# Memory normalisers in the last pair of heads, and half of the down weights' pieces inside a reordered down projection

### Which function is being tuned?

```python
# attention, 16 heads of 128, D = 2048, S = 2048, M = 4 memories
q = x @ w_q.T; k = x @ w_k.T; v = x @ w_v.T
sigma_q = elu(q) + 1.0
a_mem = einsum('bsd,mde->mbse', sigma_q, memories)
raw = einsum('bsd,md->mbs', sigma_q, memory_norms)        # the normalisers
per_mem = a_mem / clip(raw, 1e-6, None)[..., None]
w = softmax(raw.mean(axis=-1), axis=0)
mem_out = einsum('mbse,mb->bse', per_mem, w)
local_out = causal_softmax_attention(q, k, v)
g = sigmoid(gate)
x = layernorm(x + (g * mem_out + (1.0 - g) * local_out) @ w_o.T)
# feed-forward: activations rounded to 8 bits a token, weights to {-1, 0, 1} * mean|w|
h = square(relu(bitlinear(x, w_up)))                      # 2048 -> 4096
x = layernorm(x + bitlinear(h, w_down))                   # 4096 -> 2048
```

### What was edited?

The normaliser matmuls leave the query units. They become two cells of sixteen 512-wide matmuls each ("r") and a turn ("c") in steps 122 to 124 of the last pair, fed from sigT; the first retrieval cells move to steps 125 to 131. The query units use six banks of PSUM in place of four. A head's first scores wait for its own four key cells. The last four blocks of sigma are issued ahead of the turn at step 120 instead of behind that of step 121, and the load of memory 1 waits for sigT. The pieces and magnitudes of the retrieval stage are spread otherwise. Of the 64 down pieces 32 are made beside the up projection and 32 beside the first sixteen cells of the down projection, which now takes columns 0 and 1 of all token blocks first and then columns 2 and 3 block by block. The output tiles have eight buffers instead of four, and the last tile is scaled and stored in two halves.

```diff
-FIRST_MEM = {123: [0], 124: [1], 125: [2], 126: [3], 127: [4], 128: [5], 129: [6], 130: [7]}
+LATE = {122: [("r", 0, 0)], 123: [("r", 0, 1)], 124: [("c", 0, 0)]}
+LATE.update({125 + i: [("m", 0, i)] for i in range(6)})
+LATE[131] = [("m", 0, 6), ("m", 0, 7)]
...
-NA, NM, NP = 40, 64, 128
+NA, NM, NU, NP = 40, 64, 96, 128
+DOWN = ([(ss, u) for u in range(2) for ss in range(8)] + [(ss, u) for ss in range(8) for u in (2, 3)])
 def pieces_m(i):
-    return NA + max(0, min(NM - NA, (i - 2) // 3))
+    return NA + max(0, min(NM - NA, (i - 4) // 4))
 def mags_m(i):
-    return 64 + max(0, min(64, (i - 5) * 64 // 104))
+    return 64 + max(0, min(64, (i - 20) * 64 // 90))
 def pieces_u(c):
-    return NM + max(0, min(NP - NM, (c - 1) * 64 // 59))
+    return NM + max(0, min(NU - NM, c * (NU - NM) // 58))
+def pieces_d(i):
+    return NU + max(0, min(NP - NU, (i + 1) * (NP - NU) // 13))
...
-        wdn = [... for u, at in enumerate((65536, 114688, 81920, 98304))]
+        wdn = [... for u, at in enumerate((65536, 81920, 114688, 98304))]
-        yd = [... for i in range(4)]
+        yd = [... for i in range(8)]
...
         # GpSimd queue: memory 1
             g.wait_ge(s_mm, LAST_PAIR + 12)
+            g.wait_ge(sig_in, 256)
             memory(1)
...
         # GpSimd queue: down blocks and x2
             g.wait_ge(cell_mm, UP + 48)
-            made(NM + 40)
-            g.dma_start(wdn[2][:, 0:8192], ...).then_inc(wd_in[2], 16)
-            made(NP)
-            g.dma_start(wdn[1][:], ...).then_inc(wd_in[1], 16)
+            made(NM + 24)
+            g.dma_start(wdn[1][:, 0:8192], ...).then_inc(wd_in[1], 16)
+            made(NU)
+            g.wait_ge(cell_mm, DN)
+            g.dma_start(wdn[1][:, 8192:16384], ...).then_inc(wd_in[1], 16)
             g.wait_ge(x2_st[0], 64)
             g.wait_ge(x2_st[1], 64)
-            g.wait_ge(cell_mm, DN)
-            g.dma_start(wdn[2][:, 8192:16384], ...).then_inc(wd_in[2], 16)
-            g.dma_start(yd[0][:], x2d.ap()[0:128, :]).then_inc(x2_in[0], 16)
-            g.dma_start(wdn[3][:], wdn8.ap()[384:512, :]).then_inc(wd_in[3], 16)
-            for ss in range(1, 8):
-                if ss >= 4:
-                    g.wait_ge(out_st[ss % 4], 16)
-                g.dma_start(yd[ss % 4][:], ...).then_inc(x2_in[ss % 4], 16)
+            for ss in (0, 1, 2, 3, 4, 5, 7, 6):
+                if ss >= 6:
+                    g.wait_ge(sq_s, 28 if ss == 7 else 32)
+                g.dma_start(yd[ss][:], ...).then_inc(x2_in[ss], 16)
+            made(NP)
+            for u in (2, 3):
+                g.dma_start(wdn[u][:], ...).then_inc(wd_in[u], 16)
...
         # SyncE queue
             for step in range(NSTEP + 1):
+                if step == LAST_PAIR + 8:
+                    sy.wait_ge(ac_mm, CELL["v", 7, 15] + 1)
+                    sigma(range(4, 8))
                 if step:
                     turn(step - 1)
...
-                if step == LAST_PAIR + 9:
-                    sy.wait_ge(ac_mm, CELL["v", 7, 15] + 1)
-                    sigma(range(4, 8))
...
-            for k in range(4):
-                turn_r(28 + k)
+            for i in range(16):
+                while stored < pieces_d(i):
+                    store(stored)
+                    if stored + 3 < NP:
+                        fetch(stored + 3)
+                    stored += 1
+                if i < 4:
+                    turn_r(28 + i)
...
         # TensorE
-            def raw(n):
-                oc, lc = QUNITS[n]
-                t.wait_ge(q_ev, n + 1)
-                t.matmul(ps[4 + lc % 2][0:M4, ...], mntb[:, oc * M4:(oc + 1) * M4],
-                         own_half(sig[n % 6][:]), start=(oc == 0), stop=(oc == NCK - 1)).then_inc(raw_mm, 1)
             for n, (oc, lc) in enumerate(QUNITS):
-                if n >= 4:
-                    t.wait_ge(q_ev, n - 3)
+                if n >= 6:
+                    t.wait_ge(q_ev, n - 5)
...
-                if n >= 2:
-                    raw(n - 2)
...
+            def normalisers(half):
+                t.wait_ge(sig_in, 256)
+                dst = free_cell(("r", 0, half))
+                for dc in range(NCK):
+                    mm = t.matmul(dst[0:M4, 0:CH], mntb[:, dc * M4:(dc + 1) * M4],
+                                  sigT[:, dc * OWN + half * CH: dc * OWN + (half + 1) * CH],
+                                  start=(dc == 0), stop=(dc == NCK - 1))
+                mm.then_inc(ac_mm, 1)
...
             def scored(step):
-                if step % 16 == 0:
-                    t.wait_ge(ac_ev, CELL["k", p, 7] + 1)
+                if step % 8 == 0:
+                    t.wait_ge(ac_ev, CELL["k", p, 3 + 4 * (h % 2)] + 1)
...
         # VectorE
+            def coefficients():
+                v.wait_ge(ac_ev, CELL["c", 0, 0] + 1)
+                ...
+                if step == 125:
+                    coefficients()
...
+            for i in range(16):
+                down_cell(i)
+                while pieces < pieces_d(i):
+                    ternary(pieces)
+                    pieces += 1
             for ss in range(8):
-                for u in range(4):
-                    down_cell(ss, u)
+                down_stats(ss)
+                down_stats(8 + ss)
+                for i in (16 + 2 * ss, 17 + 2 * ss):
+                    down_cell(i)
+                    down_stats(i)
...
+            v.wait_ge(l2b_v, 8)
+            v.tensor_scalar(yd[7][:, 1024:2048], yd[7][:, 1024:2048], rs2[:, 7:8], nb2[:, 7:8], ALU.mult, ALU.add
+                            ).then_inc(ob_v, 1)
```

More of the change, by code:

```diff
@@ L61, in beside @@
     if step >= NSTEP or (t >= 8 and p == NPAIR - 1):
-        return [("m", 0, ss) for ss in FIRST_MEM.get(step, [])]
+        return LATE.get(step, [])
     return [("v", p, t), ("v", p, 8 + t)] if t < 8 else [("k", p + 1, t - 8)]
@@ L199, in build_program @@
                for j in range(8)]
-        wdn = [tile("wdn%d" % u, 128, NCI * CH, F8, at) for u, at in enumerate((65536, 114688, 81920, 98304))]
+        wdn = [tile("wdn%d" % u, 128, NCI * CH, F8, at) for u, at in enumerate((65536, 81920, 114688, 98304))]
         rA, rB, rC = (tile("r%d" % i, 128, DI, BF16, at) for i, at in enumerate((57344, 180224, 188416)))
@@ L205, in build_program @@
         rqT = [tile("rqT%d" % ss, 128, DI, BF16, 8192 * ss) for ss in range(8)]
-        yd = [tile("yd%d" % i, 128, D, F32, 131072 + 8192 * i) for i in range(4)]
+        yd = [tile("yd%d" % i, 128, D, F32, 131072 + 8192 * i) for i in range(8)]
         magc = tile("magc", 128, 1, F32, 208896)
@@ L247, in build_program @@
         mem_in = [sem("mem_in%d" % i) for i in range(4)]
-        q_mm, q_cp, q_ev, q_relu, q_exp, raw_mm, raw_v = (
-            sem(n) for n in ("q_mm", "q_cp", "q_ev", "q_relu", "q_exp", "raw_mm", "raw_v"))
+        q_mm, q_cp, q_ev, q_relu, q_exp = (sem(n) for n in ("q_mm", "q_cp", "q_ev", "q_relu", "q_exp"))
         sig_st = [sem("sig_st%d" % i) for i in range(6)]
@@ L270, in build_program @@
         wd_in = [sem("wd_in%d" % i) for i in range(4)]
-        x2_in = [sem("x2_in%d" % i) for i in range(4)]
+        x2_in = [sem("x2_in%d" % i) for i in range(8)]
         xr_in, x2_st = [sem("xr_in0"), sem("xr_in1")], [sem("x2_st0"), sem("x2_st1")]
@@ L281, in build_program @@
         s2_v, sq_s, rq_v = (sem(n) for n in ("s2_v", "sq_s", "rq_v"))
-        l2a_v, l2_s, l2b_v, ob_s = (sem(n) for n in ("l2a_v", "l2_s", "l2b_v", "ob_s"))
+        l2a_v, l2_s, l2b_v, ob_s, ob_v = (sem(n) for n in ("l2a_v", "l2_s", "l2b_v", "ob_s", "ob_v"))
         WO, UP, DN = 0, 32, 96
@@ L436, in pool_program @@
             g.wait_ge(cell_mm, UP + 48)
[L437 to L440 removed]
+            made(NM + 24)
+            g.dma_start(wdn[1][:, 0:8192], wdn8.ap()[128:256, 0:8192]).then_inc(wd_in[1], 16)
+            made(NU)
+            g.wait_ge(cell_mm, DN)
+            g.dma_start(wdn[1][:, 8192:16384], wdn8.ap()[128:256, 8192:16384]).then_inc(wd_in[1], 16)
             g.wait_ge(x2_st[0], 64)
             g.wait_ge(x2_st[1], 64)
[L443 to L450 removed]
+            for ss in (0, 1, 2, 3, 4, 5, 7, 6):
+                if ss >= 6:
+                    g.wait_ge(sq_s, 28 if ss == 7 else 32)
+                g.dma_start(yd[ss][:], x2d.ap()[ss * 128:(ss + 1) * 128, :]).then_inc(x2_in[ss], 16)
+            made(NP)
+            for u in (2, 3):
+                g.dma_start(wdn[u][:], wdn8.ap()[u * 128:(u + 1) * 128, :]).then_inc(wd_in[u], 16)
         def sync_program(sy):
@@ L582, in sync_program @@
                     stored += 1
-            for k in range(4):
-                turn_r(28 + k)
-            for ss in range(8):
-                sy.wait_ge(ob_s, ss + 1)
-                sy.dma_start(out.ap()[ss * 128:(ss + 1) * 128, :], yd[ss % 4][:]).then_inc(out_st[ss % 4], 16)
+            for i in range(16):
[6 more added lines that the diff above has]
+                    turn_r(28 + i)
+            for ss in range(7):
+                sy.wait_ge(ob_s, ss + 1)
```

(97 more changed lines are left out.)

10 lines of the change are left out of this document (4 added, 6 removed).

### What does the profiler show before the change?

How to read it: one execution, slowest core, us unless ns; L and a number is a source line. 1 busy time by engine, 2 the same in 40 slices (tenths; PEclk the granted TensorE clock), 3 DMA queues, 4 the chain that set the end, 5 groups by cost and what they waited for, 6 DMA issues and landing times.

```text
span 1993.2 us, 28519 instructions; the slowest of 8 cores (1965.7 to 1993.2 us)
## 1 busy us (share of the span) xinstructions
PE 1861.0 (93%) x10044; PEld 966.4 (48%) x10044; DVE 1014.1 (51%) x1543; ACT 515.6 (26%) x791; POOL 88.3 (4%) x170
## 2 busy tenths in 40 slices
PE   4999999999999999986997999999999979969998
PEld 1434346576576576563443444444444434424443
DVE  0236764566656664442336666442667847832222
ACT  1323222444444444442000000000222534540000
POOL 3000000000000000000100000001000000000000
PEclk9999999999999999998998999999999989979999
DMA  9948773777777775675899998666757999982211
GB/s 153 169 106 217 241 228 73 148 150 175 159 150 149 167 149 99 111 161 103 184 208 234 242 238 214 169 157 134 248 160 231 237 191 248 251 268 85 85 43 43
DMA packets 302774, 337.58 MB, mean 169 GB/s; under 512 B 229163, under 2 KB 245676, under 8 KB 294828
## 3 DMA queue, kind: packets, MB, share of 16 engines
q1 hardware_dynamic: 278732, 218.29, 42.8%
q0 software_dynamic: 23904, 117.47, 28.3%
HBM read 323.13 MB, written 37.75 MB: 181 GB/s over the span
## 4 chain that ended last, share of the span: by engine, by line
PE 68%; DMA 17%; DVE 6%; issue 4%; ACT 3%; SPq 1%; POOL 0%; DVEq 0%; ACTq 0%; POOLq 0%
PE ps_all L670 19%; PE ps_all L824 11%; PE ps_all L639 10%; PE ps_all L629 10%; PE ps_all L610 8%; DMA wstu<-wdnB 4%; DMA swdn<-wdnB 3%; PE ps_all L706 3%; PE ps_all L688 3%; DMA xTb<-xB 2%; DMA yb<-x_own 2%; DMA sigd<-sig 2%; ACT pp L886 1%; DMA wdn<-toutu 1%; DMA swst<-wupB 1%
## 5 line engine op out<-in xcount | busy, mean ns | idle before, releaser
L670 PE MATMUL ps_all<-mem,sigT 128*128 128x512 bf16 x2048 | 451.0, 382 | 22.8 <-DMA sigT<-sigd 20.9
L670 PEld LDWEIGHTS ps_all<-mem,sigT 128*128 128x128 bf16 x2048 | 201.0, 99 | 265.2 <-issue 31.6
L1020 DVE TENSOR_REDUCE nmax<-ps_all 128x1 f32<-128x256 f32 (+7 forms) x128 | 173.7, 1357 | 265.5 <-PE ps_all L691 240.0
L610 PE MATMUL ps_all<-xTb,wq 128*128 128x512 bf16 x1024 | 241.9, 391 | 27.3 <-DMA xTb<-xB 26.6
L824 PE MATMUL ps_all<-wdn,rqT 128*128 128x512 fp8e4 x1024 | 223.8, 382 | 18.1 <-DMA wdn<-wdn 18.1
L810 PE MATMUL ps_all<-wup,xqT 128*128 128x512 fp8e4 x1024 | 223.1, 381 | 14.5 <-DVE r L1147 14.4
L629 PE MATMUL ps_all<-xTb,kw 128*128 128x512 bf16 x1024 | 232.3, 381 | 3.3 <-ACT vv L862 3.3
L639 PE MATMUL ps_all<-vw,xTb 128*128 128x256 bf16 x2048 | 234.0, 273 | 0.0
L639 PEld LDWEIGHTS ps_all<-vw,xTb 128*128 128x128 bf16 x2048 | 199.6, 98 | 28.0 <-issue 1.4
L886 ACT ACTIVATE pp<-ps_all,nmax 128x256 bf16<-128x256 f32 (+7 forms) x128 | 156.0, 1219 | 102.4 <-DVE nmax L1020 100.6
L610 PEld LDWEIGHTS ps_all<-xTb,wq 128*128 128x128 bf16 x1024 | 96.8, 100 | 149.8 <-issue 42.1
(11 more groups left out here) (130 smaller groups left out, 1375.0 us busy)
## 6 DMA issues: line engine op xcount, KB each, us to landing
swst<-wupB SPq DMA_DIRECT2D x64, 512.0 KB, 5.1
mem<-memB POOLq DMA_DIRECT2D x64, 512.0 KB, 16.7
swdn<-wdnB SPq DMA_DIRECT2D x64, 512.0 KB, 11.4
wstu<-wdnB SPq DMA_DIRECT2D x64, 512.0 KB, 5.2
wsta<-wupB SPq DMA_DIRECT2D x40, 512.0 KB, 4.5
wstm<-wupB SPq DMA_DIRECT2D x24, 512.0 KB, 14.2
wq<-wqB POOLq DMA_DIRECT2D x16, 512.0 KB, 50.6
xTb<-xB POOLq DMA_DIRECT2D x16, 512.0 KB, 56.1
```

Of the source, the lines that this page charges most:

```text
L610: mm = t.matmul(ps[n % 4][:, 0:CH], wq[oc][:, dc * 128:(dc + 1) * 128], xTb[:, lc * 8192 + dc * CH: lc * 8192 + (dc + 1) * CH], start=(dc ...
L670: mm = t.matmul(dst[:, 0:CH], sigT[:, dc * OWN + ss * 128: dc * OWN + (ss + 1) * 128], memt[mem_slot(k)][:, dc * CH:(dc + 1) * CH], start= ...
L1020: v.tensor_reduce(nmax[:, c:c + 1], scores(step), AX.X, ALU.max, negate=True).then_inc(mx_v, 1)
```

### How fast was the old version?

| | before |
|---|---|
| median of 3 runs | 1994.39 us (1994.38 to 1996.94) |
| the profiled execution's own time | 1994.78 us |
| span of its slowest core (core 1) | 1993.2 us; the eight: 1965.7 to 1993.2 |
| PE (TensorE matmul) busy | 1861.0 us, 93% |
| DVE (VectorE) busy | 1014.1 us, 51% |
| ACT (ScalarE) busy | 515.6 us, 26% |
| moved by DMA | 337.58 MB, mean 169 GB/s |

### Did it help?

New time over old: 0.9697, so faster.

| | before | after |
|---|---|---|
| median | 1994.39 us (4 runs) | 1937.49 us (4 runs, 1933.02 to 2042.96) |
| ratio, 95% interval | | 0.9697 [0.9661, 0.9733] |
| profiled execution, its time | 1994.78 us | 1936.75 us |
| span of the slowest core; of the eight | 1993.2; 1965.7 to 1993.2 us | 1935.2; 1920.3 to 1935.2 us |

The 2042.96 us run had a disturbed die and is left out of the ratio. The change made the kernel 57 us faster; 1951 us were forecast. (The two medians alone give a ratio of 0.9715, inside the interval.)

A forecast was written before the change was run, and what follows sets the result against it. TensorE, 93% busy, was taken to bound nearly all of the kernel; the stage terms summed to -49.5 us, 6 us were kept back, giving 1951 us, 1930 to 1974 in 8 of 10 cases.

The forecast's parts named there:

- Query stage: Query units: 62 small normaliser matmuls go and six banks remove part of VectorE's sigma waits, -18 us in all.
- The small matmuls' price: Query units: each small normaliser matmul costs about 0.25 us of TensorE, 62 of them 15 us.
- the forecast's 3 us: Query units: six banks instead of four should remove part of the 8.1 us of waits for VectorE's sigma.
- the strongest way to the other side: At about 200 GB/s mid-down-projection waits some 50 us, not 18; late magnitudes hold back the query gain: about 2005 us.
- Pairs: Scores wait for their own half of the keys; most of 8.7 us of kT waits goes, -7 us.
- Last pair: Of the 20.9 us sigma wait about 5 stays; normaliser matmuls, turn and waits add about 9: -7 us.
- both causes that the forecast named: Last pair: sigma is issued some 6 us sooner, and memory 1 no longer loads beside it.
- Up stage: Up projection: half as many pieces, so part of the 14.4 us of waits behind VectorE goes, -6 us.
- down stage: Down projection: the 18.1 us wdn wait goes, about 8 us comes back before the third column, -10 us.
- Tail: End of the kernel: the halved last output saves 1.5 us.
- The 6 us kept back for waits that move: Whole kernel: 6 us held back from the -49.5 us sum for waits that move.
- the forecast's 275 GB/s: Down projection: DMA rate seen from 1750 to 1770 us, at which the sixteen cells' transfers take about 118 us.

### Why the forecast held, and where its sum was wrong

The kernel fell from 1994.39 to 1937.49 us because TensorE lost waits in three places and small matmuls in one. Per core, as the mean of the eight: last pair and retrieval together 500.4 to 479.7 us (-20.7), query units and first keys 305.8 to 291.1 us (-14.7), up and down projection 470.9 to 457.7 us (-13.2), the rest -1.7. The slowest core gained 8 us more than the mean (-58.0 against -50.3 us in the profiled executions), because the waits that went had been longest on the slowest cores: the retrieval took 450.0 to 458.9 us over the cores and now 446.5 us on each, the up projection 222.5 to 240.4 us and now 221.0 to 229.2 us. That the result lay inside the stated range is in part luck: the terms that the forecast named come to some 36 us of its 49.5 in the mean of the cores, and the retrieval, which it did not name, made up for it with some 15 us.

- **The step that failed: the sum had no term for the retrieval.** The forecast went through query stage, pairs, last pair, up and down and passed over the two lines that spread the ternary pieces and the magnitudes (sums of absolute weights, made on VectorE for the threshold) otherwise over the retrieval. TensorE had waited 9.7 and 4.3 us (core 6) at the first turned block for a VectorE that stood behind unlanded magnitude fetches; now it doesn't wait. With these two lines alone put back the retrieval grew from 446.5 to 463.7 us and the kernel took 1960.18 us. These 17.2 us are more than the whole 13.5 us between forecast and result; other terms fell short.
- **Query stage, -18 us forecast, -14.7 measured.** The small matmuls' price was right: 62 that wait for nothing, put back, lengthen the stage by 14.8 us, 15 were forecast. Their waits were worth more than the forecast's 3 us: 62 that wait for sigma lengthen it by 28.5 us, with the six banks in place. So the two banks more, which the forecast credited, don't take these waits away; what does is that no matmul asks for a sigma two units old any more. But 11.4 us are given back behind it, where TensorE waits for the last sigma at the first keys (8.9 and 3.9 us on core 6); VectorE is late there after waiting 20.0 us for magnitude fetches from 200 to 273 us. The forecast had named late magnitudes only in the strongest way to the other side. Moving TensorE's wait four key cells on shortened the keys by 8.9 us; the time, 0.9684 of the kernel before against 0.9697, can't be told from the changed kernel's.
- **Pairs, -7 us forecast, -1.9 measured.** The 8.7 us of waits for the keys at the scores went, and 5.7 us came back at the value cell right behind them, which needs one of the two banks that the keys' evictions still hold. A wait was taken off one matmul, not off the resource.
- **Last pair, -7 us forecast, some -5 measured, right in mechanism.** TensorE's wait for sigT, the turned sigma that the retrieval reads, fell from 17.9 to 21.3 us to 4.6 to 6.0 us; 5 were forecast. With 7 us of retrieval cells moved behind the last scores, the -12.4 us of the stage are some -5: the wait fell by 14.7 us in the mean of the cores, and the rest, some 9 us, is what the normalisers' cells and their turn cost, as forecast. With the load of memory 1 let go beside the last four blocks of sigma the wait was 16.9 to 19.0 us again, with those blocks issued one turn later, as before, 9.1 to 9.7 us: both causes that the forecast named hold, and the load beside the blocks is the larger. The written wait of memory 1 for sigT does nothing measurable by itself: without it the time was 1939.52 us, because the load also waits for scores that now come behind sigT.
- **Up stage, -6 us forecast, -5.6 measured; down stage, -10 forecast, -7.6 measured.** With the down projection and all 64 pieces put back as before, the up stage took 233.7 us instead of 224.3 and the down stage 240.1 instead of 233.4. The down stage's new wait came in the forecast's size and in another place: 8 us were forecast at the down weights before the third column; on core 6 8.1 us came at rqT, the turned input, of the last token block and 1.8 us at the weights (4.7 to 9.6 and 0.4 to 5.5 us over the cores). The forecast took it from the bytes in flight; the wait came by way of a queue, so that the sizes agree is in part luck. SyncE issues the last turns of rqT behind piece stores that wait for VectorE, which from 1690 to 1750 us waited 8.1 us for x2, 10.9 us for piece stores and 7.3 us for fetches. The first of the last four turns then held SyncE for 13.82 us, where the median turn takes 1.24 us, with seven loads of x2 issued ahead of it; ScalarE waited 23.5 us for it before it could write the third. That the loads of x2 hold the turn up is read from the times, not tested.
- **Tail, -1.5 us forecast, -0.8 measured.** The 6 us kept back for waits that move were too few: the 11.4 us at the first keys and the 5.7 us at the values are such waits.

What stays open: whether another order of the down projection's loads takes the 8 us at rqT away, whether fewer magnitudes in the query stage would save the give-back, what the two banks more are worth without the small matmuls, and how the retrieval's gain splits between pieces and magnitudes; none of these was tried.

### What carries over to other kernels?

Go through every line of a change for what it moves in time, the schedules of side work too: two lines that spread side work on VectorE otherwise were worth 17.2 us here, more than the 14.7 us that the query units and the first keys gained. When a wait is taken off one instruction, look at which buffer or queue it waited behind and who meets that next; here the next user of the PSUM banks (5.7 us) and the first consumer of the stage's last result (11.4 us) took part of it back. And where the time is that of the slowest core, look at the spread of each stage over the cores: waits that only some cores have are worth more than the mean.

### What was not expected of the hardware?

The DMA engines moved more than the forecast's 275 GB/s: from 1710 to 1750 us of the changed kernel, with x2, pieces and transposes in flight, 315 GB/s at a busy share of 1.05 (the last three columns are clock, share and GB/s). TensorE's granted clock in that stretch is 0.92; its 8.05 us wait for rqT ends at 1749.33 us.

```profile
1693.00:1710.00 17.00, 17.00 (x80) 7.72 (x79) 7.84 (x15) 8.97 (x8) 4.18 (x8) 1.00 0.83 263
1710.00:1750.00 40.00, 31.95 (x147) 14.30 (x146) 20.71 (x22) 4.48 (x4) 0.53 (x1) 0.92 1.05 315
1750.00:1810.00 60.00, 60.00 (x270) 26.81 (x269) 47.53 (x51) 0.00 (x0) 1.05 (x2) 0.97 0.74 223
```

A wait can cost TensorE more than its own length. In a query unit of the kernel before (core 6), the sixteen matmuls behind a wait of 4.04 us took 5.30 us and the next sixteen 3.63 us, 1.67 us less, with the granted clock at 0.76 of full from 204 to 211 us. The Trainium skill, page "TensorE: Matmul & The Clock Gate", Part 1, says that the engine's clock has a slow and a full level, 1.2 and 2.4 GHz, and that activity releases the slow one. The trace agrees with two levels: of those sixteen matmuls of 512 columns, seven start 426 to 427 ns apart (1.2 GHz) and the last ones 216 ns apart (2.4 GHz).
